# First loads of a transformer-block kernel regrouped into contiguous tiles

## The diff under test

x for the first group (tiles 0 to 3) is laid out in DRAM with each 128 by 256 tile contiguous and loaded in four loads of one tile, each with a semaphore; VectorE waits tile by tile in the first two statistics steps. The second half of x is a contiguous array of its own with 4 KB rows, in one load as before. Each of the eight gate/up blocks of 128 by 512 becomes contiguous in DRAM; the five loads stay. The constants are split in two tiles and two loads: the vectors (18 columns) first, then identity and Hadamard matrix (256 columns). The bytes moved and the arithmetic are the same.

```diff
-            load_x(0, 0, 2)
-            load_x(1, 2, TT)
+            for t in range(TT):
+                sp.dma_start(xs[:, t, :], x_v[:, t, :]).then_inc(x_tile_in[t], 16)
             for n in range(3):
                 load_ug(n)
-            load_x(2, TT, KT)
+            sp.dma_start(xs[:, TT:KT, :].rearrange("p t d -> p (t d)"), late_x).then_inc(late_x_in, 16)
...
-                cols = slice(first * 4 * P, (first + count) * 4 * P)
-                sp.dma_start(ug_raw(n), ug[:, cols]).then_inc(ug_in[n], 16)
+                sp.dma_start(raw_ug[:, first:first + count, :], ug_v[:, first:first + count, :])\
+                    .then_inc(ug_in[n], 16)
...
-            x_v = x.rearrange("p (t d) -> p t d", d=D)
+            x_v = x.rearrange("(t p) d -> p t d", p=P)
+            ug_v = ug.rearrange("(j p) n -> p j n", p=P)
...
-            act.dma_start(consts_sb[:, :], c_consts).then_inc(consts_in, 16)
+            act.dma_start(vec, c_vecs).then_inc(vec_in, 16)
+            act.dma_start(mats[:, :], c_mats).then_inc(mats_in, 16)
...
         for t in tiles:
+            if tile_in:
+                e.wait_ge(tile_in[t], 16)
             last = nc.vector.bn_stats(self.stats[:, t, :], src[:, t, :])
...
-        "ug": np.stack([gate, up]).transpose(4, 1, 3, 0, 2).reshape(P, JC * DC * 2 * P),
+        "ug": np.stack([gate, up]).transpose(1, 4, 3, 0, 2).reshape(JC * P, DC * 2 * P),
...
-        tokens = x[row][token_order(k)].reshape(KT, P, D).transpose(1, 0, 2).reshape(P, KT * D)
-        arrays = {"x": np.ascontiguousarray(tokens),
-                  "c_consts": np.ascontiguousarray(np.concatenate([ident, had, vecs], axis=1)),
+        tokens = x[row][token_order(k)].reshape(KT, P, D)
+        arrays = {"x": tokens[:TT].reshape(TT * P, D),
+                  "late_x": np.ascontiguousarray(tokens[TT:].transpose(1, 0, 2).reshape(P, (KT - TT) * D)),
+                  "c_vecs": np.ascontiguousarray(vecs),
+                  "c_mats": np.ascontiguousarray(np.concatenate([ident, had], axis=1)),
```

More of the change, by code:

```diff
@@ L39 @@
 VEC_UP, VEC_GATE, SIGN_UG, SIGN_DP, NV = 0, JC, 2 * JC, 2 * JC + DC, 2 * JC + DC + JC
-CONST_COLS = 2 * P + NV
 UG_LOADS = [(0, 1), (1, 1), (2, 2), (4, 2), (6, 2)]
@@ L299, in half, with dve_stats @@
         return range(h * self.tiles // 2, (h + 1) * self.tiles // 2)
-    def dve_stats(self, e, part, src):
+    def dve_stats(self, e, part, src, tile_in=None):
         nc, tiles = self.nc, self.half(part % 2)
         for t in tiles:
+            if tile_in:
+                e.wait_ge(tile_in[t], 16)
             last = nc.vector.bn_stats(self.stats[:, t, :], src[:, t, :])
@@ L472, in pe_down, with build @@
         last.then_inc(self.half_down_done if half == 0 else self.down_done, 1)
-def build(nc, x, c_consts, ug, dn, ws_dp, wq, wk, wv, wo, c_bias, out):
+def build(nc, x, late_x, c_vecs, c_mats, ug, dn, ws_dp, wq, wk, wv, wo, c_bias, out):
     spill = nc.dram_tensor("w_dn_spill", [P, 2 * JC * D], F32).ap()
@@ L485, in build @@
         minus_half, scrap = sb("minus_half", [P, TT]), sb("scrap", [P, TT])
-        consts_sb = sb("consts", [P, CONST_COLS])
-        ident, raw_had, vec = consts_sb[:, 0:P], consts_sb[:, P:2 * P], consts_sb[:, 2 * P:CONST_COLS]
+        vec, mats = sb("vec", [P, NV])[:, :], sb("mats", [P, 2 * P])
+        ident, raw_had = mats[:, 0:P], mats[:, P:2 * P]
         w_ug = sb("w_ug", [P, 2, JC, DC, 2, P], F32R)
@@ L555, in build @@
             ffn2 = Ffn(nc, whole, second, "ffn2", Q, bank, w_ug, w_dn2, vec)
-        consts_in, dn_in, ws_in = sem("consts_in"), sem("dn_in"), sem("ws_in")
+        vec_in, mats_in, dn_in, ws_in = sem("vec_in"), sem("mats_in"), sem("dn_in"), sem("ws_in")
         ug_in = [sem(f"ug_in{n}") for n in range(len(UG_LOADS))]
-        x_in = [sem(f"x_in{part}") for part in range(3)]
+        x_tile_in, late_x_in = [sem(f"x_tile_in{t}") for t in range(TT)], sem("late_x_in")
         bias_in = sem("bias_in")
@@ L720, in load_ug @@
                 first, count = UG_LOADS[n]
-                cols = slice(first * 4 * P, (first + count) * 4 * P)
-                sp.dma_start(ug_raw(n), ug[:, cols]).then_inc(ug_in[n], 16)
-            def load_x(part, first, last):
-                sp.dma_start(xs[:, first:last, :], x_v[:, first:last, :]).then_inc(x_in[part], 16)
-            load_x(0, 0, 2)
-            load_x(1, 2, TT)
+                sp.dma_start(raw_ug[:, first:first + count, :], ug_v[:, first:first + count, :])\
+                    .then_inc(ug_in[n], 16)
+            for t in range(TT):
+                sp.dma_start(xs[:, t, :], x_v[:, t, :]).then_inc(x_tile_in[t], 16)
             for n in range(3):
                 load_ug(n)
-            load_x(2, TT, KT)
+            sp.dma_start(xs[:, TT:KT, :].rearrange("p t d -> p (t d)"), late_x).then_inc(late_x_in, 16)
             load_ug(3)
@@ L1003, in _ @@
                     if a[0] == 0:
-                        pe.wait_ge(consts_in, 16)
+                        pe.wait_ge(mats_in, 16)
                     if LN1_GROUP[a[0]] > 0:
@@ L1202, in consts @@
             def consts():
-                dve.wait_ge(consts_in, 16)
+                dve.wait_ge(vec_in, 16)
                 nc.vector.tensor_scalar(sign_ug, sign_ug, D ** -0.5 / FFN_SCALE * FFN_SCALE, None, ALU.mult)\
@@ L1209, in consts @@
                                                ALU.mult, ALU.mult).then_inc(consts_done, 1)
+                dve.wait_ge(mats_in, 16)
                 nc.vector.tensor_scalar(had[:, 1, :], raw_had, -1.0, None, ALU.mult)
@@ L1331, in _ @@
                 elif kind == "ln1_stats":
-                    dve.wait_ge(x_in[min(a[0], 2)], 16)
-                    ln1.dve_stats(dve, a[0], group_of(xs, a[0] // 2))
+                    if a[0] == 2:
+                        dve.wait_ge(late_x_in, 16)
+                    ln1.dve_stats(dve, a[0], group_of(xs, a[0] // 2), x_tile_in if a[0] < 2 else None)
                 elif kind == "ln1_apply":
```

## The computation

```python
x = x + 0.5 * ffn(layernorm(x))          # x: (2, 1024, 256) fp32
x = x + attention(layernorm(x))          # 16 heads of 128, causal, ALiBi
x = x + 0.5 * ffn(layernorm(x))

def ffn(x):
    x = fwht(x * SU_ug) / 64             # Walsh-Hadamard over 256
    up   = x @ W_up.T   * (Wscale_ug[:1024] * 64)
    gate = x @ W_gate.T * (Wscale_ug[1024:] * 64)
    h = fwht(silu(gate) * up * SU_dp) / 64
    return h @ W_down.T * (Wscale_dp * 64)
```

## Where the time went without the edit

| | |
|---|---|
| time, median of 3 runs | 303.69 us (302.71 to 317.08) |
| the profiled execution's own time | 304.52 us |
| its span on the slowest core (core 2) | 302.7 us |
| spans of the eight cores | 298.6 to 302.7 us |
| TensorE busy | 284.3 us, 94% |
| VectorE, ScalarE, GpSimd busy | 62%, 46%, 30% |
| chain that ended last: TensorE, VectorE, DMA | 79%, 9%, 4% |
| part of it: load of x | 3% |

### One profiled run, no edit

The page is one execution under the profiler, slowest core; times in us unless marked ns, Lnnn a source line. Parts: engine busy times, 40 slices in busy tenths (PEclk is TensorE's granted clock), DMA queues, the critical chain, the costliest instruction groups (busy, mean ns, idle before and its releaser), DMA issues.

```text
span 302.7 us, 4777 instructions; the slowest of 8 cores (298.6 to 302.7 us)
## 1 busy us (share of the span) xinstructions
PE 284.3 (94%) x1783; PEld 254.1 (84%) x1783; DVE 186.3 (62%) x433; ACT 138.3 (46%) x282; POOL 89.9 (30%) x91
## 2 busy tenths in 40 slices
PE   6399999999999988998999999999998999998996
PEld 2298787799899977987899999889997989887895
DVE  0848976852855765887746769556772776326443
ACT  1156444630455334857535467225663274223341
POOL 0637100430104203396146532014564053001000
PEclk9678899999999999999999999999999999999999
DMA  6981000019300001215013410001293000000001
GB/s 140 342 232 50 3 0 0 3 51 365 89 0 2 0 17 33 74 38 137 2 39 92 115 37 2 0 0 37 69 303 115 0 1 3 2 0 0 2 0 35
DMA packets 7318, 18.40 MB, mean 61 GB/s; under 512 B 896, under 2 KB 1664, under 8 KB 6912
## 3 DMA queue, kind: packets, MB, share of 16 engines
q1 hardware_dynamic: 7152, 17.96, 20.0%
q10 hardware_dynamic: 144, 0.14, 0.3%
HBM read 15.48 MB, written 2.36 MB: 59 GB/s over the span
## 4 chain that ended last, share of the span: by engine, by line
PE 79%; DVE 9%; DMA 4%; ACT 3%; issue 3%; POOL 1%; POOLq 0%; ACTq 0%; DVEq 0%
PE bank L51 23%; PE bank L53 22%; PE bank L52 22%; PE bank L866 4%; DMA xs<-in_x 3%; PE bank L401 2%; DMA w_raw<-in_wo 2%; DVE y L326 2%; PE bank L990 1%; PE bank L919 1%; PE bank L339 1%; PE bank L908 1%; DVE ln_stats L304 1%; DVE bank L446 1%; DVE prob L1270 1%
## 5 line engine op out<-in xcount | busy, mean ns | idle before, releaser
L795 POOL TENSOR_TENSOR w_split<-w_raw,w_split 128x512 fp32r<-128x512 f32 x28 | 35.8, 1290 | 36.1 <-ACT w_split L1108 36.1
L801 POOL TENSOR_SCALAR prob<-prob,inv_sum 128x128 f32<-128x128 f32 (+7 forms) x32 | 24.1, 752 | 60.3 <-DVE inv_sum L1370 60.3
L51 PE MATMUL bank<-ffn_y_t,w_ug 128*128 128x512 f32 (+1 forms) x100 | 36.4, 364 | 0.4 <-DVE keys L459 0.2
L51 PE MATMUL bank<-keys,q_abs 128*128 128x512 f32 (+3 forms) x96 | 34.6, 361 | 2.2 <-DVE minus_max L1270 1.3
L53 PE MATMUL bank<-ffn_y_t,w_ug 128*128 128x512 f32 (+1 forms) x100 | 35.9, 359 | 0.0
L52 PE MATMUL bank<-ffn_y_t,w_ug 128*128 128x512 f32 (+1 forms) x100 | 35.8, 358 | 0.0
L1130 ACT ACTIVATE prob<-prob,minus_max 128x128 f32<-128x128 f32 (+7 forms) x32 | 24.8, 775 | 23.6 <-DVE minus_max L1270 23.4
L51 PE MATMUL bank<-p_t,value 128*128 128x512 f32 (+1 forms) x96 | 33.2, 346 | 0.9 <-DVE p_t L1282 0.8
L53 PE MATMUL bank<-p_t,value 128*128 128x512 f32 (+1 forms) x96 | 33.3, 347 | 0.0
L52 PE MATMUL bank<-p_t,value 128*128 128x512 f32 (+1 forms) x96 | 33.2, 346 | 0.0
L53 PE MATMUL bank<-keys,q_abs 128*128 128x512 f32 (+3 forms) x96 | 32.9, 342 | 0.0
(11 more groups left out here) (136 smaller groups left out, 713.6 us busy)
## 6 DMA issues: line engine op xcount, KB each, us to landing
w_raw<-in_wv SPq DMA_DIRECT2D x8, 256.0 KB, 2.9
w_raw<-in_wo SPq DMA_DIRECT2D x8, 256.0 KB, 3.0
w_dn_spill<-q_abs SPq DMA_DIRECT2D x1, 2048.0 KB, 10.6
q_abs<-w_dn_spill SPq DMA_DIRECT2D x1, 2048.0 KB, 11.5
raw_ug<-in_ug SPq DMA_DIRECT2D x3, 512.0 KB, 11.9
w_raw<-in_wq SPq DMA_DIRECT2D x6, 256.0 KB, 3.0
w_raw<-in_wk SPq DMA_DIRECT2D x6, 256.0 KB, 2.6
raw_dn<-in_dn SPq DMA_DIRECT2D x1, 1024.0 KB, 13.6
```

The lines of the kernel that those rows point to most:

```text
L51: nc.tensor.matmul(out, lhs[HI], rhs[HI], start=start, stop=False, **kw)
L795: nc.gpsimd.tensor_tensor(split(*a, LO), w_raw[:, n % RAW, :], split(*a, HI).bitcast(F32), ALU.subtract).then_inc(w_lo, 1)
L801: nc.gpsimd.tensor_scalar(row, row, inv_sum[:, u % KT:u % KT + 1], 1.0, ALU.mult, ALU.mult)\
```

## Expected

The prediction took the kernel after the first 20 us as bound by TensorE and unchanged, and the start by the wait for x. The sum was 303.7 - 1.5 = 302.2 us, with a range of 299.3 to 304.4.

## On the chip

The kernel now needs 4.1% more time.

The changed kernel took 314.95 us, median of 4 executions (314.19 to 316.90). The kernel before took 310.38 us beside it (302.71, 303.69, 317.08 and 318.60). The ratio on record is 1.0406, with a 95% interval of 1.0293 to 1.0519. I had forecast 302.2 us, with a range of 299.3 to 304.4.

What follows compares the result with a forecast made beforehand.

Steps and rivals of the forecast that it cites:

- The sum's base: Whole kernel: 303.7 us before the change; everything after the first 20 us is TensorE-bound and the same work.
- Tiles 0 and 1 land sooner, by 1.5 us, and the chain gains as much: Start, 7.61 us wait for x: contiguous tiles gain 2 us less half of 0.7, some 1.5 us.
- Twice the packets of x cost 0.7 us of queue time: Start, x loads: 512 packets for 256, about 3.0 us against 2.2, a 0.7 us loss if packets set the pace.
- Constants and gate/up blocks end no wait: Start: their new layout counts only as far as it lets x land sooner; no separate gain.
- The half clock after the warm-up is met all the same: Clock at half from 8.3-10 to near 19.4 us: work starting 1.5 us earlier still meets it; counted as nothing.
- The strongest way to the other side: Start: added packets and two further issues ahead of the weights land x 0.9 us later, giving 304.6 us.

Runs made afterwards that it cites:

- the second session: Changed kernel run again without edit, beside the kernel before: 301.32 us, median of 10 executions, ratio 0.9929; held-start and partial-change kernels ran as its companions.

## Looking back

### Why the prediction was wrong on the time and right on the start

The prediction was a time of 302.2 us, 1.5 us below the 303.7 before. The measured time was 314.95 us, outside the range. It went the other way: 4.06% above the kernel before (interval 2.93 to 5.19%), a figure that sets three executions with the stretch told of below against two without it.

**The main cause of the measured 314.95 us is a long stretch in which two or four of the eight cores had 0.81 of TensorE's full clock, in each of the four executions.** The mean clock of these cores was 0.89 to 0.90 over the whole kernel in all four. In the profiled one, cores 2 to 5 had it from about 21 to 181 us and took 311.2 to 312.3 us, while the four others, with the same program, took 296.2 to 297.6. The longer the slowest core's stretch, the longer the kernel: 15.5 us here, 11.5% fewer matmuls in 135 us.

**The stretch isn't the cost of the change.** The kernel before had it too, in 12 of 46 executions (two of them, in the first session, are known by their times of 317.08 and 318.60 us alone). And where both had it, the changed kernel was still the faster one: its six executions between 314 and 320 us took 314.19 to 316.90 us (median 315.2), the ten of the kernel before 316.06 to 319.40 (median 318.5). In later sessions the changed kernel had it in 5 of 22 and the kernel before in 10 of 42. Without it, the changed kernel took 0.9929 (0.9902 to 0.9956) and 0.9924 (0.9897 to 0.9951) of the time before, in two sessions: 2.2 to 2.3 us faster. With the start held back by a wait on the first gate/up block, the stretch came again in all 6 executions, in the profiled one only after 140 us, where no early start can have brought it on. With the same held kernel on zeros it came in none of 10, which points to the load of the operands. That these ten ran in another session, on another chip, than the six keeps it short of shown.

The Trainium skill, "TensorE: Matmul & The Clock Gate", Part 1, section "Seeing it yourself", describes a limit to 13/16 of the clock that takes a whole die once three of its cores run dense matmuls, and that zero operands don't trip. The level (0.81) agrees with this case, and so does the outcome with zeros (0 of 10). The scope doesn't: in the profiled execution cores 2 and 3 had a mean clock of 0.897 and 0.894 while cores 0 and 1 of the same die had 0.994 and 0.989, and most executions, with all eight cores running the same dense program, had 0.97 to 1.00 on every core.

The page's row of granted clock of the kernel before, in 40 slices (tenths of full speed):

```profile
PEclk9678899999999999999999999999999999999999
```

Step by step:

- *The sum's base.* I wrote that everything behind the first 20 us "is the same work" and let it take the same time. The work is the same, the clock isn't: that is the step that failed. Both signs were in what I had. One of three executions before was at 317.08 us, and the row of granted clock of the profile before has the digit 8 in its fourth and fifth slice, 22.7 to 37.8 us, where TensorE was busy throughout: a level that is neither full nor half, and to which the sum gave no price. A session in which all four executions drew the stretch was outside a range that ended at 304.4 us.
- *Tiles 0 and 1 land sooner, by 1.5 us, and the chain gains as much.* Right in direction, mis-sized, and with the wrong wait. On the slowest core before, their load ended at 8.34 us; on the slowest core of the changed kernel in the second session the statistics of tile 1 started at 3.96 us, 4.4 us sooner. But the wait that now ends last is that for tile 3, which landed at 7.05 us. The second 1/sqrt started at 8.06 us there and at 10.82 before. Of these 2.76 us, 1.3 are the step from 8.34 to 7.05, and 1.5 are what I hadn't counted: the statistics of tiles 0 to 2 now run while tile 3 is still on its way. The reason I gave, that slow early packets set the landing, fits: in the first 6.5 us the cores moved 131 to 148 GB/s in place of 92 to 114, and with all of the change but the loads of x they moved 73 to 115.
- *Twice the packets of x cost 0.7 us of queue time.* Put too high. In the first 10 us the main queue carried 1173 packets in place of 763 at 69.8% of the engines' time in place of 66.6%, 95 ns for one in place of 140: 0.3 us. With the constants' queue, which went from 8.4% to 5.0%, not even that shows. The Trainium skill, "DMA: Bandwidth & Descriptors", section "Specifications", gives 512 B as the smallest transfer for line rate; rows of 1 and 2 KB at nearly the same time per byte agree with it.
- *Constants and gate/up blocks end no wait.* Right. With them alone, and x as before, the kernel took 304.00 us, a ratio of 1.0009 (0.9975 to 1.0043); with x alone 300.42 us, 0.9880 (0.9813 to 0.9946).
- *The half clock after the warm-up is met all the same.* Right for most cores, not for all. In the second session core 0 of the changed kernel started its transposes at 7.87 us after 0.94 us of idle time, kept the full clock and ended at 294.0 us. Core 7 started at 7.80 us, but after 1.58 us of idle time, and fell to half all the same; it ended at 296.1. Core 6 started at 8.77 us, had 0.50 from 9 to 14 us and ended at 297.2. Core 4 had the same start and the same early fall, but ended at 300.1: around 136 us it waited 2.22 us for weights, and its clock fell to half once more, with 21 matmuls from 137.5 to 141.5 us where core 6 got through 33. In the kernel with x alone changed, the two slowest cores of the profiled execution (300.0 and 299.3 us) had the same idle time (2.22 and 2.23 us) and the same second fall. So the slowest core was one that fell twice, and the second fall, in what I had called the same work, was in no term of the sum.
- *The strongest way to the other side.* I named x landing 0.9 us later, for 304.6 us, which is itself above the 304.4 where my range ended. It landed sooner, and the loss came from a thing that the prediction didn't speak of.

What stays open: why the first session drew the stretch in four executions of four, and the held kernel in six of six, when the others had it in about a quarter. In the session of the held kernel all its 6 executions had the stretch and 10 of 43 of the others; as separate draws at that share, six of six would come about once in 6000 times (an estimate, 10/43 to the sixth power). So either the held start makes the stretch likelier, or executions of one kernel are not separate draws; no run separates the two. A small effect of the change on how often it comes is not ruled out either, by 9 of 26 against 12 of 46. What starts it at 21 us in one execution and after 140 in another wasn't found. Nor was it separated whether contiguous rows or four loads in place of two bring the gain of x, as no run had one without the other.

### What to carry to other kernels

On eight cores, look at span and clock of every core before a ratio is believed: when some cores of one execution end 15 us earlier than others with the same program, count executions with and without the low clock for both kernels, and compare only those without. Where a chain starts with a load and then a serial pass over it, loading by contiguous tile with a semaphore each gains twice, in landing (1.3 us here) and by hiding the pass (1.5 us), and the added packets cost 0.3 us at most. A shorter idle time ahead of the first dense work can spare a core the half clock (294.0 us, after 0.94 us of idle time, against 297.2 after 2.67), but the kernel gains that only when the latest core does too.

### What the runs showed of the hardware that wasn't expected

- A granted clock of 0.81 came in long stretches (about 160 us in one trace, from 142 us to the end in another), on pairs of cores (0 and 1, 2 and 3, 4 and 5, 6 and 7) or two pairs, in other places from execution to execution. Where it filled half the kernel it cost 15 to 16 us; the executions at 329 to 332 us had a mean clock of 0.81 to 0.82 on their slowest cores.
- It cost less than the clock ratio says: 11.5% fewer matmuls at 19% less clock.
- With x and weights of zeros, none of 10 executions had it; the six of the same kernel on real data, all with it, ran in another session on another chip.
- An idle time of 2.22 us in the middle of dense work (around 136 us) was followed by half clock for about 3 us. On the other seven cores of that execution the idle time at that place was 0.32 to 0.36 us, and the clock stayed at 1.00.
- Eight cores loading at once moved 73 to 158 GB/s each in the first 6.5 us, and 249 to 415 from 9 to 12 us.
- In the first profile of the kernel before, all eight cores had 0.81 for a short while from about 25 us (until 31 us on cores 4 to 7, until 39 to 40 us on cores 0 to 3); no trace of the two later sessions has that.
